# GpSimd adds the text for blocks one to eight of each later quarter, in place of blocks two to seven

**Profiler page.** How to read it: one execution, slowest core, us unless ns; L and a number is a source line. 1 busy time by engine, 2 the same in 40 slices (tenths; PEclk the granted TensorE clock), 3 DMA queues, 4 the chain that set the end, 5 groups by cost and what they waited for, 6 DMA issues and landing times.

```text
span 538.2 us, 9878 instructions
## 1 busy us (share of the span) xinstructions
PE 483.3 (90%) x3280; PEld 297.3 (55%) x3280; DVE 413.9 (77%) x1419; ACT 347.3 (65%) x304; POOL 169.2 (31%) x119
## 2 busy tenths in 40 slices
PE   7897879668999988999989999999799999799992
PEld 5441223103444543555645556689799786676881
DVE  4999999899977899898798978476366663867620
ACT  1899999999999999999898998441011111011110
POOL 2000007160039371049353145046222212233232
PEclk9799999788999999999999999999999999999997
DMA  4104930046323047133376344736988979565512
GB/s 140 41 0 163 426 126 1 1 161 236 129 79 88 12 163 214 42 129 99 99 201 158 125 142 118 273 93 220 348 268 293 301 231 330 136 185 149 148 21 28
DMA packets 33081, 82.29 MB, mean 153 GB/s; under 512 B 4583, under 2 KB 25191, under 8 KB 26247
## 3 DMA queue, kind: packets, MB, share of 16 engines
q1 hardware_dynamic: 25200, 72.05, 37.6%
q0 software_dynamic: 7232, 9.59, 10.1%
q10 hardware_dynamic: 599, 0.02, 0.1%
HBM read 65.49 MB, written 16.16 MB: 152 GB/s over the span
## 4 chain that ended last, share of the span: by engine, by line
ACT 34%; DMA 27%; PE 21%; issue 7%; DVE 5%; POOL 5%; POOLq 0%; DVEq 0%; ACTq 0%
ACT hbuf L767 28%; DMA out<-y_sb,meta 22%; PE rho L876 8%; PE h_ps L918 6%; ACT hbuf L773 5%; DMA out<-y_sb,late_id 5%; PE y_bank L930 5%; POOL row_scratch L683 2%; POOL hbuf L668 1%; POOL out L693 1%; PE h_ps L821 1%; ACT hgT L799 1%; PE misc L856 1%; DVE rows L1172 1%; DVE hbuf L1109 1%
## 5 line engine op out<-in xcount | busy, mean ns | idle before, releaser
L767 ACT ACTIVATE hbuf<-hbuf 128x2048 f32<-128x2048 f32 (+3 forms) x160 | 248.6, 1612 | 14.8 <-DVE hbuf L1109 14.8
L1109 DVE TENSOR_SCALAR hbuf<-featT,txtb 128x512 f32<-128x512 f32 x514 | 221.5, 495 | 0.4
L876 PE MATMUL rho<-hbuf,wpad 128*32 128x512 f32 x1232 | 165.7, 623 | 26.0 <-ACT hbuf L773 15.2
L693 POOL DMA_INDIRECT out<-y_sb,meta x37 | 84.8, 2292 | 220.8 <-DVE y_sb L1334 103.8
L930 PE MATMUL y_bank<-w_sb,hgT 128*128 x528 | 124.3, 384 | 4.2 <-DVE y_sb L1334 4.1
L918 PEld LDWEIGHTS h_ps<-xsT,w_st 128*128 128x128 f32 x960 | 110.8, 192 | 29.3 <-issue 22.2
L918 PE MATMUL h_ps<-xsT,w_st 128*128 128x128 f32 x960 | 117.1, 278 | 5.1 <-DVE xsT L1303 2.4
L930 PEld LDWEIGHTS y_bank<-w_sb,hgT 128*128 128x128 f32 x528 | 96.6, 190 | 34.4 <-issue 23.2
L799 ACT ACTIVATE hgT<-h_ps 128x1024 f32<-128x1024 f32 x33 | 33.6, 1018 | 117.7 <-PE h_ps L918 117.7
L876 PEld LDWEIGHTS rho<-hbuf,wpad 128*32 128x32 f32 x1232 | 30.3, 110 | 113.9 <-ACT hbuf L767 40.5
L1309 DVE STREAM_TRANSPOSE xsT<-xs 32x64 f32<-32x64 f32 x272 | 64.1, 236 | 3.5
(11 more groups left out here) (171 smaller groups left out, 293.6 us busy)
## 6 DMA issues: line engine op xcount, KB each, us to landing
w_st<-in_w SPq DMA_DIRECT2D x30, 1024.0 KB, 5.0
hbuf<-in_w SPq DMA_DIRECT2D x15, 1024.0 KB, 7.8
w_sb<-in_w SPq DMA_DIRECT2D x8, 1024.0 KB, 13.1
row_scratch<-pad SPq DMA_DIRECT2D x33, 132.5 KB, 2.8
xs<-row_scratch SPq DMA_DIRECT2D x33, 132.5 KB, 4.9
x_res<-in_x SPq DMA_DIRECT2D x4, 512.0 KB, 5.8
out<-x_res SPq DMA_DIRECT2D x4, 512.0 KB, 5.0
hgT<-in_x SPq DMA_DIRECT2D x3, 512.0 KB, 3.7
```

The lines of the kernel that those rows point to most:

```text
L693: g.indirect_dma_start(out=out, out_offset=bass.IndirectOffsetOnAxis(ap=meta[at, slot4, 0:1].bitcast(I32), axis=0), in_=y_sb[at, slot4 % 2 ...
L767: ins = s.activation(h, h, ACT.Tanh)
L876: ins = t.matmul(rho[q % 2][32 * j:32 * j + 32, :], wpad[:, c, 31 - r:63 - r], hbuf[:, k % HB, j, :], start=(k == 0), stop=(last and c == ...
L1109: ins = v.tensor_scalar(hbuf[:, k % HB, j:j + 1, :], featT[:, c, q:q + 1, :], txtb[:, c, bb, CG * r + j:CG * r + j + 1], None, ALU.add)
```

**Starting point.**

| What | Value |
|---|---|
| time, median of 3 runs | 543.1 us (542.48 to 546.02) |
| the profiled execution's own time | 539.94 us |
| its span | 538.2 us |
| PE busy | 483.3 us (90%) |
| DVE busy | 413.9 us (77%) |
| ACT busy | 347.3 us (65%) |
| POOL busy | 169.2 us (31%) |
| from 160 to 192 us: busy of PE, DVE, ACT | 29.58, 26.47, 31.47 of 32 us |
| from 285 to 360 us: busy of PE, DVE, ACT | 74.18, 58.62, 58.57 of 75 us |
| ACT, two tanh over four summed units each (at 170.48 us) | 3.71 us |
| ACT, three tanh over one own unit each (at 186.00 us) | 1.93 us |
| POOL, the 18 sums, line 668 | 32.7 us busy |

**Reference program.**

```python
h = tanh(txt_proj[:, None, :, :] + feat_proj[:, :, None, :] + b)   # 2 x 1024 x 77 x 256
rho = einsum('bftd,d->bft', h, w)                                  # scores, then mask and softmax
att = softmax(rho + mask)
w_s, b_s = tanh(att @ txt @ Wcw.T), tanh(att @ txt @ Wcb.T)
x = x + tanh(g0) * (w_s * layernorm(x) + b_s)
# then a mixture of 8 experts, top 2 of each token:
x = x + tanh(g1) * sum_e gate_e * (gelu(layernorm(x) @ w1[e].T) @ w2[e].T)
```

**Patch.** Two tables of constants and three calls change. In the second, third and fourth quarter, GpSimd sums one unit in blocks 0 to 7 (before: 1 to 6), and ScalarE has one own unit less in blocks 0 and 7. VectorE's number of sums in these blocks stays: three in block 0, one in block 7. Six own units of ScalarE (two in each of three quarters) so become six sums of GpSimd. The two more sums of a quarter stand in the same place of GpSimd's program as the others.

```diff
         OWN = tuple(tuple(map(int, q)) for q in ("3332201001001001001001001001001001001001",
-               "1002222331111100000000000000000000000000",
-               "1002222331111100000000000000000000000000",
-               "3000222331111100000000000000000000000000"))
+               "0002222231111100000000000000000000000000",
+               "0002222231111100000000000000000000000000",
+               "2000222231111100000000000000000000000000"))
         BY_GPSIMD = tuple(tuple(map(int, q)) for q in ("0000000000000000000000000000000000000000",
-               "0111111000000000000000000000000000000000",
-               "0111111000000000000000000000000000000000",
-               "0111111000000000000000000000000000000000"))
+               "1111111100000000000000000000000000000000",
+               "1111111100000000000000000000000000000000",
+               "1111111100000000000000000000000000000000"))
...
-            sums(41, 42, 43, 44, 45, 46)
+            sums(40, 41, 42, 43, 44, 45, 46, 47)
             root(0)
             scatter(0)
             pool.wait_ge(x1_out, 16 * 1)
             add(0, 0)
-            sums(81, 82, 83, 84, 85, 86)
+            sums(80, 81, 82, 83, 84, 85, 86, 87)
             add(1, 1)
             root(1)
             scatter(1)
             add(2, 2)
             add(3, 3)
             add(4, 0)
             pool.wait_ge(x1_out, 16 * 2)
-            sums(121, 122, 123, 124, 125, 126)
+            sums(120, 121, 122, 123, 124, 125, 126, 127)
             add(5, 1)
             add(6, 2)
             root(2)
```

**Predicted.** ScalarE was taken as nearly full where the change acts. Roots 2.2 + 2.0 us late, three quarters reaching the end, give +3.2; less 1 saved in ScalarE, about +2.2 us: 545.3 us, range 541.5 to 549.0.

**After the run.** Run time went up by 0.8%.

With the change the kernel takes 547.84 us (545.6 to 550.33), against 543.1 us before, seven runs of each: ratio 1.008, 95% interval 1.0054 to 1.0107, so 4.3 us slower, between 2.9 and 5.8. The profiled execution took 545.6 us, with a span of 543.9 us.

What follows compares the result with a forecast made beforehand.

Steps and rivals of the forecast that it cites:

- the root of the second quarter would not be held up: GpSimd, second quarter: it had idled 4.13 us before its root, against 3.5 us of new sums, so the root does not move.
- the third quarter's root would be 2.2 us late: GpSimd, third quarter: only 1.35 us idle before the root, which comes at about 182.3 us in place of 180.13.
- the fourth's would be 2.0 us late: GpSimd, fourth quarter: 1.49 us idle before the root, which comes about 2 us late behind two more sums.
- ScalarE would meet the delay at block 7's sum: VectorE waits for the root ahead of block 7's sum, for which ScalarE already waited 0.36 us; most of both delays reaches ScalarE.
- the discount: End of the kernel: of 2.2 + 2.0 us late, three quarters reach the end, as TensorE carries some backlog: +3.2 us.
- The saving of 1 us in ScalarE: ScalarE's tanh: an own unit takes 0.64 us, as part of a larger tanh 0.46 us; six save some 1 us.

**Why the prediction was right, and where its terms were off.**

The change makes the kernel slower by 0.8% (0.54 to 1.07%), because GpSimd takes the root of `var2` late in the third and the fourth quarter: two more sums stand ahead of it in its fixed order. In the profile VectorE's wait for the root grew from 1.6 to 4.0 us in total, and ScalarE stood idle 2.73 us in the third quarter. With the roots of these two quarters taken ahead of the eighth sum and of an expert add, and all else as changed, 3.4 us of the 4.3 came back (ratio 1.0017 in place of 1.008). With two sums that nobody reads put in the place of the new ones, and ScalarE's work as it was, the kernel was slower by nearly as much (1.0059, from 1.0031 to 1.0087). Time and direction came out as forecast: 547.8 us in a range of 541.5 to 549.0, most likely within 1%. The forecast rise of 2.2 us was half of the measured 4.3.

The delay of like instructions against the kernel before, one profiled execution of each, gives every term a size:

- That the root of the second quarter would not be held up, because GpSimd idles there, held: the changed kernel still waits 2.90 us for `var` there, and with the change in that quarter alone the time is 0.9999 of before (0.9973 to 1.0025).
- A term is missing there all the same. VectorE's sums take 0.82 to 0.90 us in place of some 0.47 beside a sum of GpSimd, and nine of them did so ahead of the settling, before the change five. The settling's first instruction came 1.7 us later by that, and 0.69 us of it stayed. Two other kernels with the same program up to that point lost 0.25 us (the change in the second quarter alone) and nothing (the roots ahead), so this cost depends on how the sums of the two engines fall together.
- That the third quarter's root would be 2.2 us late was right within a fifth: ScalarE's wait behind it moved all later work by 2.62 us (a delay of 1.11 just ahead of it, 3.73 behind it), of which 0.19 came back in block 7.
- That the fourth's would be 2.0 us late was too much; it was 0.78 us. The prediction took GpSimd's idle time of 1.49 us right ahead of the root for all its slack. But the second of the two expert adds ahead of that root had itself waited 4.22 us for VectorE's output before the change. The eight sums took 3.4 us longer than the six; the add's wait shrank to 3.08 us, now for the landing of the first add, which took up 1.1 us, and the 1.49 us took up the next part.
- That ScalarE would meet the delay at block 7's sum missed the place, not the size: it met it at the router's exponential, inside block 6, with 2.73 us of idle time, while the wait at block 7 stayed at 0.36 us. The own unit saved in block 7 gave back 0.19 us afterwards (a delay of 3.73, then 3.54).
- The step that failed was the discount, "three quarters to reach the end, as TensorE carries some backlog". None of it was seen: the delay is 3.54 us from 189 to 254 us of the kernel before's time and 4.32 us at 271 us. ScalarE is busy all of the 48 us from 195 to 243 us, so what it loses once it doesn't win back.
- The saving of 1 us in ScalarE was right in size but was counted as if all of it reached the end. Each own unit that went is worth about 0.18 us (in block 7 of the third quarter the delay falls from 3.73 to 3.54), some 1.1 us for six. With the roots ahead one can follow it: block 7 of the second quarter gave its share back at once as a longer wait for VectorE's sum in block 8 (0.81 us in place of 0.61), block 0 of the fourth at the next expert tile, block 7 of the fourth at a wait for VectorE's sums (2.19 us in place of 1.98). Less than half of the 1.1 us stayed, and the eighth sum beside the settling cost 0.32 us twice. So that kernel was not faster than before (1.0017, from 0.9989 to 1.0044).

By the traces the sum is then 0.69 + 2.35 + 0.78 = 3.8 us, the savings that stayed already taken off, and it lies in the measured 2.9 to 5.8 us. That the forecast got even half of the rise is in part luck: the fourth root, put 1.2 us too late, and the discount, which took off 1.05 us that stayed, cancel. The missing term of the second quarter and the savings that did not stay make up most of the rest. The 5.7 us between the two profiled spans also hold two stretches of TensorE partly at 1.2 GHz, worth 1.6 and 1.8 us, that the profiled execution of before happened not to have; at the end of the kernel the last adds take up 2.2 us of the delay, slow stretches included, and how much of the change's own 3.8 us they take up in a usual execution is open.

**What to carry to other kernels.**

An engine that is 31% busy is not free. Before giving it work, look in its timeline at the next instruction that someone waits for, and at the idle time directly ahead of it: that is the slack (here 4.13, 1.35 and 1.49 us against 3.5 us of new work), and with several instructions in between, each one's wait is slack of its own, as far as nothing else then ends that wait. If it doesn't suffice, put the new work behind that instruction, and see what it makes slower there: one GpSimd sum beside VectorE's settling cost 0.32 us here. And let a saving on one engine count only where that engine doesn't already wait for the one that feeds it.

**What the runs showed of the hardware.**

A GpSimd sum of 128x512 and VectorE's work slow each other, by parts of their length. VectorE's sums of the changed kernel while GpSimd is idle (first fence, 60 to 80 us) and beside GpSimd's sums (second, 86 to 93 us); the figures are the ns of the shortest, median and longest:

```profile
L1109 DVE TENSOR_SCALAR hbuf<-featT,txtb x39: 465/477/490, 59.6 to 79.8; 128x512 f32<-128x512 f32 x39
```

```profile
L1109 DVE TENSOR_SCALAR hbuf<-featT,txtb x11: 474/823/903, 86.0 to 92.6; 128x512 f32<-128x512 f32 x11
```

A sum of VectorE is up to 0.43 us longer. GpSimd's sum took 1.56 us beside VectorE's small instructions of the settling, and 14.51/8 = 1.81 us a piece beside VectorE's sums. Of those small instructions most were as long as before; the product of `lg_n` and `scale`, both in SBUF, took 0.50 us in place of 0.19 when two more sums of GpSimd stood right behind the root.

The Trainium skill, page "SBUF — State Buffer", section "SBUF: two separate sides", says that the pair of ports which the two share is an exclusive lock, between a GpSimd instruction and a VectorE one in a 2-port mode, or between one of GpSimd that reads SBUF and one of VectorE with two inputs in SBUF: who starts first has it for the whole instruction, and the other one fully blocks. The traces agree that the two get in each other's way, but not on how long: that product starts, at 182.19 us, 0.22 us after a GpSimd sum of some 1.55 us and should by that wait for more than 1 us, but took only 0.31 us longer. Here the measurement decides.
